# Attention loop by pairs of key tiles: two score pairs, two value pairs, then two exponentials

## What was changed

The loop over key tiles goes by pairs. Both tiles' scores are issued, then both value products of the pair before, then both exponentials. The pending normalisation is emitted at the second and at the fourth pair. The last of the two value matmuls of every tile now increments the semaphore, so that their tokens stand for themselves. A helper of the quantisation gets a parameter whose default keeps its old path.

```diff
@@ _quant_pool_body
-    def _quant_pool_body(self, src, dst, F, QC, ST, c0, nb, v):
+    def _quant_pool_body(self, src, dst, F, QC, ST, c0, nb, v, src_f32=True):
...
-        shi = src.bitcast(U16).rearrange("p (k two) -> p k two", two=2)[:, :, 1:2] \
-            .rearrange("p k o -> p (k o)")
+        if src_f32:
+            shi = src.bitcast(U16).rearrange("p (k two) -> p k two", two=2) \
+                [:, :, 1:2].rearrange("p k o -> p (k o)")
+        else:
+            shi = src.bitcast(U16)
@@ -1613,46 +1616,51 @@
                                 vpk(kt, hh),
                                 ptb[:, sub * 512:(sub + 1) * 512],
                                 start=(kt == 0), stop=(kt == NT - 1)),
-                                inc=(kt == NT - 1 and sub == 1))
+                                inc=(sub == 1))
                         pv_toks[kt] = self.em.tok("tensor")
-                    for kt in range(NT):
-                        sb = 2 if kt % 2 == 0 else 4
-                        self.use_bank(sb)
-                        self.use_bank(sb + 1)
-                        self.w8("tensor", tok_qkT)
-                        for sub in range(2):
-                            self.t(lambda t, sb=sb, sub=sub, kt=kt, qtc=qtc: t.matmul(
-                                self.bankf(sb + sub),
-                                kTh[0:64, kt * 128:(kt + 1) * 128],
-                                qTh[0:64, qtc * 1024 + sub * 512:
-                                    qtc * 1024 + sub * 512 + 512],
-                                start=True, stop=True), inc=(sub == 1))
-                        self.wrote_bank(sb)
-                        self.wrote_bank(sb + 1)
-                        ptb = pT(kt % 3)
-                        self.read_bank(sb, "scalar")
-                        self.read_bank(sb + 1, "scalar")
-                        if kt >= 3:
-                            self.w8("scalar", pv_toks[kt - 3])
-                        elif prev_pv is not None:
-                            self.w8("scalar", prev_pv[{0: 15, 1: 13, 2: 14}[kt]])
-                        self.s(lambda s, sb=sb, ptb=ptb: s.activation(
-                            out=ptb, in_=self.PS[:, sb * 512:(sb + 2) * 512],
-                            func=AF.Exp, scale=0.125), inc=True)
-                        self.bank_read_done(sb, "scalar")
-                        self.bank_read_done(sb + 1, "scalar")
-                        exp_toks[kt] = self.em.tok("scalar")
-                        if kt == 1 and self._pend_epi is not None:
-                            self._pend_epi()
-                            self._pend_epi = None
-                        if kt == 2:
+                    for mt in range(0, NT, 2):
+                        for kt in (mt, mt + 1):
+                            sb = 2 if kt % 2 == 0 else 4
+                            self.use_bank(sb)
+                            self.use_bank(sb + 1)
+                            self.w8("tensor", tok_qkT)
+                            for sub in range(2):
+                                self.t(lambda t, sb=sb, sub=sub, kt=kt, qtc=qtc:
+                                       t.matmul(
+                                           self.bankf(sb + sub),
+                                           kTh[0:64, kt * 128:(kt + 1) * 128],
+                                           qTh[0:64, qtc * 1024 + sub * 512:
+                                               qtc * 1024 + sub * 512 + 512],
+                                           start=True, stop=True), inc=(sub == 1))
+                            self.wrote_bank(sb)
+                            self.wrote_bank(sb + 1)
+                        if mt == 2:
+                            if self._pend_epi is not None:
+                                self._pend_epi()
+                                self._pend_epi = None
                             self.use_bank(6)
                             self.use_bank(7)
-                        if kt == 6 and self._pend_epi2 is not None:
+                        if mt == 6 and self._pend_epi2 is not None:
                             self._pend_epi2()
                             self._pend_epi2 = None
-                        if kt >= 2:
-                            pv_mms(kt - 2)
+                        if mt >= 2:
+                            pv_mms(mt - 2)
+                            pv_mms(mt - 1)
+                        for kt in (mt, mt + 1):
+                            sb = 2 if kt % 2 == 0 else 4
+                            ptb = pT(kt % 3)
+                            self.read_bank(sb, "scalar")
+                            self.read_bank(sb + 1, "scalar")
+                            if kt >= 3:
+                                self.w8("scalar", pv_toks[kt - 3])
+                            elif prev_pv is not None:
+                                self.w8("scalar", prev_pv[{0: 15, 1: 13, 2: 14}[kt]])
+                            self.s(lambda s, sb=sb, ptb=ptb: s.activation(
+                                out=ptb, in_=self.PS[:, sb * 512:(sb + 2) * 512],
+                                func=AF.Exp, scale=0.125), inc=True)
+                            self.bank_read_done(sb, "scalar")
+                            self.bank_read_done(sb + 1, "scalar")
+                            exp_toks[kt] = self.em.tok("scalar")
                     pv_mms(NT - 2)
                     pv_mms(NT - 1)
                     self.wrote_bank(6)
```

## The program it belongs to

```python
x = x + _L0_attn_a_ref(_layernorm(x), W_write, W_read, W_beta, decay)
x = x + _L0_ffn_ref(_layernorm(x), w_gate, w_up, w_down)
x = x + _L0_attn_b_ref(_layernorm(x), Wqkv, Wo)
x = x + _L0_ffn_ref(_layernorm(x), w_gate, w_up, w_down)
...
def _L0_attn_b_ref(x, Wqkv, Wo):        # H = 16 heads, DH = 64
    qkv = (x @ Wqkv).reshape(b, l, 3, H, DH)
    q, k, v = (qkv[:, :, 0], qkv[:, :, 1], qkv[:, :, 2])
    q = q * cos + rotate_half(q) * sin
    k = k * cos + rotate_half(k) * sin
    scores = jnp.einsum('bqhd,bkhd->bhqk', q, k) * scale
    attn = jax.nn.softmax(scores, axis=-1)
    out = jnp.einsum('bhqk,bkhd->bqhd', attn, v)
    return out.reshape(b, l, d) @ Wo
```

## The kernel as it stood

| | |
|---|---|
| time, median of 2 | 6899.86 us (6898.68 to 6901.04) |
| profiled execution, its time | 6953.56 us |
| its span on the slowest core | 6952.0 us |
| PE / DVE / ACT / POOL busy, share of the span | 48% / 57% / 15% / 3% |
| chain that ended last, by engine | DVE 46%, PE 35%, DMA 7% |
| score matmuls, L1624, x1024 | 483.2 us busy, mean 575 ns, 54.5 us idle before |
| value matmuls, L1611, x512 and x512 | 262.1 and 262.2 us busy, mean 613 ns |
| exponentials, L1639, x512 | 524.3 us busy, mean 1024 ns, 1051.7 us idle before |
| granted clock, head passes 4200 to 4400 us | 0.57 |

### One profiled run, no edit

The page is one execution under the profiler, slowest core; times in us unless marked ns, Lnnn a source line. Parts: engine busy times, 40 slices in busy tenths (PEclk is TensorE's granted clock), DMA queues, the critical chain, the costliest instruction groups (busy, mean ns, idle before and its releaser), DMA issues.

```text
span 6952.0 us, 47880 instructions; the slowest of 8 cores (6882.0 to 6952.0 us)
## 1 busy us (share of the span) xinstructions
PE 3346.8 (48%) x14344; PEld 1391.5 (20%) x14344; DVE 3990.2 (57%) x4316; ACT 1027.6 (15%) x1231; POOL 198.5 (3%) x296
## 2 busy tenths in 40 slices
PE   0133333333333344444443799877998553535353
PEld 0022222222222121112121221122211121212121
DVE  0577777777776466665755533325333448484846
ACT  0311111111111100000001144401453100000000
POOL 0010000001100000000000000000000000000000
PEclk9955555555555666666666855558555576767676
DMA  7011111111111112221211000010000112121213
GB/s 124 15 38 35 37 36 36 37 37 35 38 31 30 56 50 65 66 68 52 82 45 52 19 1 0 3 34 13 1 0 7 36 59 74 59 74 59 74 59 110
DMA packets 278303, 303.92 MB, mean 44 GB/s; under 512 B 98202, under 2 KB 213658, under 8 KB 277794
## 3 DMA queue, kind: packets, MB, share of 16 engines
q1 hardware_dynamic: 258242, 236.33, 11.5%
q0 software_dynamic: 19808, 64.53, 3.9%
HBM read 266.15 MB, written 38.27 MB: 44 GB/s over the span
## 4 chain that ended last, share of the span: by engine, by line
DVE 46%; PE 35%; DMA 7%; issue 6%; ACT 3%; SPq 2%; DVEq 1%; another core or an unknown queue 0%; PEldq 0%; ACTq 0%; POOL 0%; PEld 0%; POOLq 0%
PE PS L1611 7%; PE PS L1624 6%; PE PS L1068 5%; PE PS L1072 5%; DMA bigB<-wuT_scr 2%; PE PS L322 2%; DVE bigA L1172 2%; DVE bigA L1189 2%; DVE bigA L1187 2%; DVE bigA L1176 2%; DVE qcol L1122 2%; PE PS L1725 2%; DVE bigB L816 2%; DMA bigA<-wdT_scr 1%; SPq L82 1%
## 5 line engine op out<-in xcount | busy, mean ns | idle before, releaser
L1639 ACT ACTIVATE med<-PS 128x1024 bf16<-128x1024 f32 x512 | 524.3, 1024 | 1051.7 <-PE PS L1624 1045.0
L1087 DVE TENSOR_TENSOR bigC<-PS,bigB 128x512 bf16<-128x512 f32 (+1 forms) x192 | 124.3, 647 | 808.4 <-ACT bigB L1080 805.4
L1624 PE MATMUL PS<-med 64*128 64x512 bf16 x1024 | 483.2, 575 | 54.5 <-DVE med L329 29.7
L322 PE MATMUL PS<-c_eye,bigA 128*128 128x128 bf16 (+1 forms) x1120 | 130.4, 296 | 777.9 <-DVE bigA L1203 332.2
L1080 ACT ACTIVATE bigB<-PS 128x512 bf16<-128x512 f32 (+1 forms) x192 | 107.8, 562 | 2214.4 <-PE PS L1072 2214.3
L1068 PE MATMUL PS<-bigB,med 128*128 128x512 bf16 (+1 forms) x768 | 300.6, 403 | 196.7 <-DMA bigB<-wuT_scr 196.7
L322 PE MATMUL PS<-c_eye,bigB 128*128 128x128 bf16 (+1 forms) x608 | 59.8, 271 | 593.7 <-DVE bigB L1203 591.1
L1068 PE MATMUL PS<-med 128*128 128x512 bf16 x768 | 322.0, 419 | 17.7 <-DVE xres L557 15.7
L1022 PE MATMUL PS<-bigA,bigB 128*128 128x512 bf16 x944 | 273.1, 422 | 102.6 <-DMA bigA<-wdT_scr 70.4
L1072 PE MATMUL PS<-med 128*128 128x512 bf16 x768 | 321.3, 418 | 0.0
L1072 PE MATMUL PS<-bigB,med 128*128 128x512 bf16 (+1 forms) x768 | 299.0, 401 | 0.0
(11 more groups left out here) (202 smaller groups left out, 6159.9 us busy)
## 6 DMA issues: line engine op xcount, KB each, us to landing
bigA<-wdT_scr SPq DMA_DIRECT2D x236, 256.0 KB, 2.8
bigB<-wdT_scr SPq DMA_DIRECT2D x116, 256.0 KB, 2.8
med<-wgT_scr SPq DMA_DIRECT2D x24, 1024.0 KB, 10.3
med<-wuT_scr SPq DMA_DIRECT2D x24, 1024.0 KB, 11.8
bigB<-wgT_scr SPq DMA_DIRECT2D x16, 1024.0 KB, 5.4
bigB<-wuT_scr SPq DMA_DIRECT2D x16, 1024.0 KB, 8.0
bigC<-wg POOLq DMA_DIRECT2D x44, 256.0 KB, 3.1
bigC<-wu POOLq DMA_DIRECT2D x44, 256.0 KB, 3.0
```

The costliest lines, as they stand in the source:

```text
L322: self.t(lambda t, sap=sap, i=i: t.transpose(self.bankb(bank)[0:prow, i * 128:(i + 1) * 128], sap, self.CST["eye128"][:]), inc=(i == n - 1))
L1624: self.t(lambda t, sb=sb, sub=sub, kt=kt, qtc=qtc: t.matmul(self.bankf(sb + sub), kTh[0:64, kt * 128:(kt + 1) * 128], qTh[0:64, qtc * 1024 ...
L1639: self.s(lambda s, sb=sb, ptb=ptb: s.activation(out=ptb, in_=self.PS[:, sb * 512:(sb + 2) * 512], func=AF.Exp, scale=0.125), inc=True)
```

## A guess before measuring

TensorE, mostly at 1.2 GHz, was taken to bound the attention loops. Saving 47 us on changes of shape, less 7 us for waits at pass starts, gave 40 us less: 6860 us, range 6815 to 6905.

## Measured

New time over old: 0.9952, so close to no change.

The changed kernel takes 0.9952 of the time of before, 95% interval 0.9932 to 0.9972. On the 6899.86 us of the first table that is 33 us less (19 to 47), or 6867 us. In further runs both kernels spread upward by over 1%, so the ratio, which leaves out disturbed runs, is the number to go by; the lowest times are 6898.68 us before and 6856.70 us after, 42 us apart.

A forecast was written before the change was run, and what follows sets the result against it.

The forecast's parts named there:

- The price of a change: Attention loop at 1.2 GHz: two changes of shape in a key tile cost 0.23 us, about 0.12 us each.
- The total of it: All 32 attention passes: 448 fewer changes, about 54 us at the lower clock; 47 us remain after the full-clock stretches.
- The wait at the start of a pass: Before the first value matmul, a fourth score pair waits 0.1 to 0.3 us for the second exponential; 3 to 10 us overall.
- The later normalisation: In each attention pass, the later point of the normalisation matmul may return a little; no size given.
- The worst case: Attention loop: tighter TensorE work loses some 32 full-clock bursts, about 2.8 us each, giving 6950 us; no separate chance given.
- 47 - 7: Attention loops: 47 us saved on shape changes, minus 7 us for pass-start waits, makes 40 us less.
- The unused path of the quantisation helper: Quantisation helper: the changed helper keeps its default path and costs nothing.

## Looking back

### Why the prediction was right

The forecast was 6860 us, 40 us less; the ratio of 0.9952 (0.9932 to 0.9972) makes it 33 us less, 19 to 47, and the attention stretch, from the first to the last score matmul, became 42 us shorter (median of the cores 1388.7 to 1346.4 us).

**Main cause.** TensorE bounds the loop, mostly at 1.2 GHz, and pays 0.12 us each time it goes from 64-row score matmuls to 128-row value matmuls or back. By pairs there are 14 such changes in a pass instead of 28. With all else of the change kept and only the alternation of single tiles put back, the stretch was 1381.0 us: 35 of the 42 us were gone. In the passes that ran at 1.2 GHz but for their first few matmuls, the change took 31.2 us down to 29.7, which over 32 passes is 47 us, and the loss of a few bursts (19 or more matmuls of a pass at 2.4 GHz) took some 4 us back.

**The price of a change: right.** It was read from the old trace as the difference between 1.95 us a tile and four weight loads 0.43 us apart. Three runs bear it out: two tiles fell from 3.90 to 3.66 us with two changes fewer, a tile rose from 1.95 to 2.22 us with two changes more, and with score matmuls of 128 rows a tile at 1.2 GHz took 1.70 us. The Trainium skill has a rule that fits, in TensorEngine Tiling (Array Packing), Key Properties: a change of tiling mode drains TensorE. The traces don't show a drain as such, but they show a price at each change of rows, 0.12 us at 1.2 GHz, and none at a change of columns alone. Medians over all tiles of core 5 that ran wholly at 1.2 GHz, two score and two value matmuls each (for the change, half of a pair's 3.660 us):

| changes between 64 and 128 rows in a tile | kernel | us a tile |
|---|---|---|
| 0 | 128 rows in the scores, old order | 1.707 |
| 1 | the change | 1.830 |
| 2 | before, and the old alternation put back | 1.954 |
| 4 | one matmul each in turn | 2.200 |

The four lie on a line of 0.123 us a change.

**The total of it: 54 us, of which an eighth was taken off for the full clock; the eighth was too much.** It was read from the mean clock. On core 5 the clock was full in 10% of the time of the old passes, but part of that is idle time, and only 46 of the 864 changes inside passes, 5%, fell between two matmuls at full clock. That leaves 51 us and not 47.

**The wait at the start of a pass: right in kind, too small.** Foreseen were 0.1 to 0.3 us a pass, 3 to 10 us in all. The waits of score matmuls for exponentials rose from 24.6 to 42.9 us on core 5, by 18 us, 0.57 us a pass. The step that failed took 0.86 us for the third score pair. That pair comes behind 0.89 us of idle time and ran at full clock, in 0.43 us, so it was done sooner and the fourth pair stood longer: 0.53 us. Most of this longer wait is only the time that the faster pair had saved. Set against a third pair at 1.2 GHz the start of a pass is 0.1 us later, the lower end of what was foreseen; in the old kernel, though, this pair often ran at full clock too, on core 5 in 18 of the 32 passes (28 after).

**The later normalisation: "may return a little"; 8 us by itself, and next to nothing in the changed kernel.** Moved alone, it made the stretch 8 us shorter, nearly all of it in the passes with a burst: 28.2 us instead of 30.2, the other passes unchanged. The changed kernel has hardly any such pass left. So the 8 us can't be added to what the grouping brings. It has to be said against the 35 us, too: they were measured from a kernel with 28.2 us bursts, which the grouping gives up. That the grouping would be worth some 42 us with the normalisation at its old place follows from the passes, but was not run.

**The worst case, losing the full clock's bursts: it happened in part, and cost little.** It was said that 32 bursts might go, at 2.8 us each. The few matmuls at full clock with which nearly every pass begins stayed (5.4 of 64 before, 6.2 after, in passes without a burst). The old trace has only three to five passes a core with a real burst (some 20 matmuls), and the new one has a single one on all eight cores. In the old kernel each was worth 1 us and no more, because a pass that ran fast came to the broadcast matmul before the reciprocal was ready. With the normalisation later it is worth 2.9 us (28.2 against 31.1), the price that was foreseen. Core 5, before:

```profile
4013.08 0.62 PE L1611 MATMUL PS<-med,bigA 128*65 128x512 bf16 x2
4013.68 0.59 PE L1624 MATMUL PS<-med 64*128 64x512 bf16 x2
4017.57 0.59 PE L1683 MATMUL PS<-bigB,c_ones_col 1*64 1x512 bf16 x2 [3.30 <-DVE bigB L1674]
```

The account of a pass without a burst: 14 x 0.12 = 1.7 us less for the changes, 0.6 us more for the exponentials, 0.1 us less for the copies before the value matmuls (4.0 us in all on core 5, none after) and 0.2 us less for one more matmul at full clock make 1.4 us, against 1.5 measured. Of the 47 us that come of it the lost bursts take some 4, which leaves 43 against 42 measured in the stretch. The forecast's 47 - 7 was near because its errors were small and worked against each other: too much taken off for the full clock, too little for the wait. That it came within 2 us of the stretch is partly luck; the mechanism was the one foreseen. The unused path of the quantisation helper was rightly held to cost nothing: the lowest times differ by 42 us, as much as the attention stretch, so no other cost shows.

### What to carry to other kernels

Where matmuls of different row counts alternate on a TensorE that sets the time, count the changes and read their price from the weight loads: the spacing inside a run of one shape against the spacing across a change. Group them as far as buffers allow, but look at what the group waits for, at its start and at the other clock: here the order that wins 0.12 us a tile at 1.2 GHz loses 0.06 us a tile at 2.4 GHz (measured with 128-row score matmuls). If the rows that would fill the array are free, try filling them with zeros first: that took away all the changes at once and was worth 3.4% here, against 0.5% for the reordering. At 0.12 us each the changes account for about 107 of its 235 us (an estimate, as if all passes ran at 1.2 GHz); most of the rest came with a higher clock, whose cause is open, so don't count on that part elsewhere. And don't add up gains that were measured one at a time: the later normalisation's 8 us came from bursts that the grouping does away with.

### What the runs showed of the hardware

- 64-row and 128-row matmuls of 512 columns have the same pace at 1.2 GHz (0.43 us, also 0.85 us a pair), so half of the rows are no saving. The Trainium skill has the same of 32 rows, in TensorE: Matmul & The Clock Gate, Why this matters for your kernels, where a single matmul of 32 rows takes as long as one of 128.
- A change between 64 and 128 rows costs 0.12 us at 1.2 GHz; a change between 128 and 65 columns of weights costs nothing that shows (0.85 us a pair either way).
- With 64-row score matmuls TensorE was granted 0.57 over 340 us on core 5. With 128 rows in the scores, the upper 64 of them zeros, and the order unchanged it was granted 0.81, and in pairs 0.92. Its busy time fell from 318.5 to 266.44 and 250.06 us, but that is in part the effect of the clock, as each matmul is shorter at full clock; the matmuls in the window grew from 824 to 1072 and 1110. The Trainium skill says on the same page, in Part 1: The HAM clock gate, that activity releases the throttle. In the old kernel TensorE was busy for all of 20.00 us and stood at 0.50, so here a busy engine was not enough. Whether the rows in use, the missing changes of shape or the waits raise the clock was not told apart.
- The 0.81 of the old order with 128 rows is more than a mean of slow and fast stretches. On core 5 it stands at 0.81 in stretches in which every matmul is slower than at full clock (a score pair 0.69 us and not 0.59); in pairs no such stretch was seen in the loop. It cost little, since a tile still took 1.1 us, the pace of the exponentials. Window and timeline, core 5:

```profile
4120.00:4140.00 20.00, 15.55 (x80) 6.36 (x78) 11.16 (x7) 13.28 (x13) 0.00 (x0) 0.81 0.00 1
4122.25 0.69 PE L1626 MATMUL PS<-med 128*128 128x512 bf16 x2
4123.37 0.68 PE L1626 MATMUL PS<-med 128*128 128x512 bf16 x2
```

- A granted clock is not a speed-up by itself. With 128 rows in the old order TensorE's waits for the reciprocal grew to 106.4 us on the profiled core, from 35.4 us before: once TensorE is fast, nearly every pass waits some 3 us for VectorE's reciprocal, which takes 6.54 us on one row of 1024.
